# One target one-hot in four moves from VectorE to ScalarE in the third pass of a graph network

## What was changed

In the third pass ScalarE now makes the low one-hot of the first tile of each group: the distance |iota - low| of 784 columns into `far`, a view of the idle buffer `ldist`, and then max(0, 1 - distance) into `low3`. VectorE makes three instead of four. ScalarE therefore waits for the `low3` buffer to come free, as VectorE does. As it now names one of four `low3` buffers, its loop is written over four groups instead of two.

```diff
+            far = ldist[:, 0:2, :].rearrange("p a n -> p (a n)")
+
-            def masks3(g, b):
+            def masks3(g, m):
 
                 if not first(g, 1):
                     eng.wait_ge(s_mask[2], g)
                 for u in range(TILE_G):
                     last = act(dist[:, u * P:(u + 1) * P], k16[:, K_H32:K_H32 + P], ACT.Abs,
                                bias=d_hi4[:, tile(g, u)], scale=-1.0)
+                last = act(far, k16[:, K_IOTA:K_IOTA + LO4], ACT.Abs, bias=d_lo4[:, tile(g, 0)], scale=-1.0)
                 last.then_inc(s_dif[2], 1)
                 eng.wait_ge(s_dif[2], g + 1)
-                act(high[b][:, :], dist[:, :], ACT.Relu, bias=1.0, scale=-1.0).then_inc(s_mask[2], 1)
+                act(high[m % 2][:, :], dist[:, :], ACT.Relu, bias=1.0, scale=-1.0)
+                if isinstance(g, int) and g == 2:
+                    eng.wait_ge(s_tab, 16 * (1 + C8))
+                if not first(g, 4):
+                    eng.wait_ge(s_scat[2], g - 2)
+                act(low3[m][:, 0, :], far, ACT.Relu, bias=1.0, scale=-1.0).then_inc(s_mask[2], 1)
...
-            def two3(g):
-                casts3(g, 0)
-                masks3(g + 1, 1)
-                casts3(g + 1, 1)
-                masks3(g + 2, 0)
+            def four3(g):
+                for m in range(4):
+                    casts3(g + m, m % 2)
+                    masks3(g + m + 1, (m + 1) % 4)
             masks3(0, 0)
-            two3(0)
-            with eng.Fori(1, STEPS - 1) as i:
-                two3(2 * i)
+            four3(0)
+            with eng.Fori(1, TURNS) as i:
+                four3(4 * i)
...
-                for u in range(TILE_G):
+                for u in range(1, TILE_G):
                     v.tensor_scalar(low3[m][:, u, :], k16[:, K_IOTA:K_IOTA + LO4], d_lo4[:, tile(g, u)], None, ALU.is_equal)
```

## What the kernel has to compute

```python
def _rgcn_layer(x, src, dst, edge_type, W, root, bias):
    out = x @ root + bias
    x_src = x[src]
    for r in range(W.shape[0]):                    # 8 relations
        mask = (edge_type == r).astype(x.dtype)
        s = segment_sum(x_src * mask[:, None], dst, num_segments=x.shape[0])
        cnt = segment_sum(mask, dst, num_segments=x.shape[0])
        agg = s / clip(cnt, 1.0)[:, None]
        out = out + agg @ W[r]
    return out
h = relu(_rgcn_layer(x, src, dst, edge_type, W1, root1, b1))      # 16 -> 32, the third pass
h = _rgcn_layer(h, src, dst, edge_type, W2, root2, b2)            # 32 -> 16, the fourth pass
```

## Baseline

| what | before |
| --- | --- |
| time, median of three | 4108.84 us |
| the profiled execution: its time, its span | 4096.99 us, 4094.9 us |
| busy over the whole span: TensorE, VectorE, ScalarE, GpSimd | 3671.8, 3692.1, 3152.4, 2911.6 us |
| busy in 2900 to 3200 us, inside the third pass: TensorE, VectorE, ScalarE, GpSimd | 294.30, 237.28, 150.93, 230.29 of 300 us |
| granted TensorE clock there | 1.00 |
| third pass's gathers on GpSimd: shortest, median | 940, 1019 ns |
| first and last of them start at | 2392.9, 3319.4 us |
| in 2600 to 3200 us: VectorE waits for gathered rows (L1428) | 113.7 us, 66 times |
| in 2600 to 3200 us: ScalarE waits before the second cast (L941) | 241.1 us, 131 times |
| in 2600 to 3200 us: ScalarE waits before the first cast (L939) | 51.5 us, 16 times |

### Its profile

One profiled execution on the slowest core, in us unless ns is written; L12 is line 12 of the kernel. 1 busy time (PEld: TensorE's weight loads), 2 busy tenths in 40 slices (PEclk: granted clock), 3 DMA queues, 4 the chain that ended last, 5 costly groups with the idle time before them and its releaser, 6 DMA issues.

```text
span 4094.9 us, 87412 instructions
## 1 busy us (share of the span) xinstructions
PE 3671.8 (90%) x22345; PEld 2253.2 (55%) x22428; DVE 3692.1 (90%) x10417; ACT 3152.4 (77%) x7710; POOL 2911.6 (71%) x2900
## 2 busy tenths in 40 slices
PE   7999999999997777677677779999999989999997
PEld 5777777777775333333333335555555545555554
DVE  9999999999998999999999978778887779999997
ACT  7999999999996798888888835455554547777776
POOL 7666666666663777777777747777777757777776
PEclk9999999999998899999988989999999999999999
DMA  3222222222221122121121221111111121212121
GB/s 70 46 44 45 45 45 45 45 45 45 45 45 38 36 41 40 40 42 39 41 40 40 41 49 19 19 20 20 20 19 19 19 36 29 29 27 30 27 29 17
DMA packets 221490, 146.71 MB, mean 36 GB/s; under 512 B 71098, under 2 KB 220686, under 8 KB 221296
## 3 DMA queue, kind: packets, MB, share of 16 engines
q0 software_dynamic: 92544, 37.95, 10.5%
q1 hardware_dynamic: 96448, 81.09, 7.7%
q10 hardware_dynamic: 32432, 26.95, 2.2%
HBM read 113.63 MB, written 32.12 MB: 36 GB/s over the span
## 4 chain that ended last, share of the span: by engine, by line
POOL 43%; PE 32%; issue 15%; DVE 7%; DMA 2%; DVEq 0%; ACT 0%; SPq 0%; POOLq 0%; ACTq 0%
POOL rows L421 30%; PE PS L479 20%; POOL rows L463 14%; PE PS L506 6%; PE PS L495 2%; PE PS L484 2%; PE PS L650 1%; DMA rows<-y_d,cidx_i 1%; DVE prod L1192 1%; DVE ysb L1468 1%; DVE stk L1176 1%; DVE msg L1334 1%; DVE ysb L1478 0%; DVE prod L1417 0%; DMA y_d<-ysb 0%
## 5 line engine op out<-in xcount | busy, mean ns | idle before, releaser
L479 PE MATMUL PS<-low,stk 128*116 128x392 bf16 (+1 forms) x7272 | 1409.6, 343 | 276.5 <-DVE stk L1176 276.3
L479 PEld LDWEIGHTS PS<-low,stk 128*116 128x116 bf16 (+1 forms) x7272 | 817.0, 123 | 729.4 <-DVE stk L1176 379.0
L421 POOL DMA_INDIRECT rows<-in_x,ysb x808 | 847.7, 1049 | 406.0 <-DVE prod L1192 217.7
L421 POOL DMA_INDIRECT rows<-row_d,ysb x808 | 790.2, 978 | 299.5 <-issue 244.7
L421 POOL DMA_INDIRECT rows<-y_d,cidx_i x708 | 712.0, 1006 | 261.3 <-issue 211.8
L463 POOL DMA_INDIRECT rows<-y_d,cidx_i x568 | 558.7, 984 | 197.0 <-issue 173.0
L1192 DVE TENSOR_TENSOR prod<-PS,rows 128x640 f32<-128x640 f32 x808 | 626.7, 817 | 23.2 <-PE PS L506 3.6
L1176 DVE TENSOR_TENSOR stk<-high,part 128x464 bf16<-128x464 bf16 (+1 forms) x1212 | 461.7, 408 | 0.2
L798 ACT ACTIVATE ldist<-k,s_lo 128x392 bf16<-128x392 f16 x808 | 436.0, 610 | 9.8 <-DVE ysb L1105 1.3
L650 PE MATMUL PS<-low,stk 128*128 128x392 bf16 x2448 | 420.7, 330 | 22.4 <-DVE stk L1478 22.2
L650 PE MATMUL PS<-ysb 128*128 128x392 bf16 x2400 | 410.5, 329 | 6.0 <-DVE ysb L1478 5.7
(11 more groups left out here) (250 smaller groups left out, 6614.0 us busy)
## 6 DMA issues: line engine op xcount, KB each, us to landing
hid_d<-hids ACTq DMA_DIRECT2D x404, 64.0 KB
hids<-hid_d SPq DMA_DIRECT2D x202, 128.0 KB
attr<-in_attr SPq DMA_DIRECT2D x202, 112.0 KB
rows<-y_d,cidx_i POOLq DMA_INDIRECT x1276, 2.4
rows<-in_x,ysb POOLq DMA_INDIRECT x808
rows<-row_d,ysb POOLq DMA_INDIRECT x808
key_r<-srow_d SPq DMA_DIRECT2D x85, 128.0 KB, 3.2
hi_r<-srow_d SPq DMA_DIRECT2D x85, 128.0 KB, 3.2
```

What stands on the lines that cost most here:

```text
L421: eng.indirect_dma_start(rows[r][:, u * (width + room) + room:(u + 1) * (width + room)], None, table, bass.IndirectOffsetOnAxis(idx[:, g * ...
L479: last = mm(PS[0:cols, ACC + half, 0:LO8], stk[b][:, part_, u * cols:(u + 1) * cols], low[b][:, u, half * LO8:(half + 1) * LO8], start=Fal ...
```

## Forecast, written ahead of the run

The prediction took GpSimd's gathers to bound the third pass, with VectorE's relief off the path. A gain of 6 us and a leak of 0 to 10 us about cancel, giving 4108 us, range 4092 to 4136 us.

## Timing with the edit

Run time went up by 0.8%.

The changed kernel takes 4141.33 us, the median of six runs (4137.12 to 4143.54), against 4107.23 us for the kernel before in the same comparison: a ratio of 1.008 with a 95% interval of 1.007 to 1.009. It is 34 us slower, and above the forecast range.

What follows compares the result with a forecast made beforehand.

Steps and rivals of the forecast that it cites:

- The gathers set the third pass: Third pass: GpSimd sets the pace, its 460 gathers taking 461.1 us and issue gaps 140.2 us of a 600 us stretch.
- With less bfloat16 work beside them the gathers get shorter, 6 us in all: Third pass: a seventh less bfloat16 work on VectorE shortens gathers by 0.25 us a turn of eight groups, 6 us in all.
- ScalarE and VectorE form a ring of 4.3 us that just fits: Third pass: ScalarE-VectorE loop grows from 2.72 to about 4.3 us; a turn takes 35.8 us against 36.6 for the gathers.
- The leak of 0 to 10 us: Third pass: with ring slack under 1 us a turn, some lost time leaks, 0 to 10 us over 25 turns.
- The slow side of the forecast, 4139 us: Third pass: ring needs 0.25 us more per group, a turn 37.8 us, 30 us over 25 turns; slower had chance 0.37.

Runs made afterwards that it cites:

- double pause: The changed kernel with ten waiting-only instructions in VectorE's program in each third-pass group, about 0.8 us a group: 4123.02 us, 1.0035 of the kernel before.

## Review

### Why the prediction was wrong

**The main cause, which the forecast put at nothing: VectorE's fourth-pass loop came to lie badly in the instruction stream.** Of 34 us lost, 25 have nothing to do with the one-hots. By taking 42 instructions out of VectorE's program in the third pass the change moved the loop of the fourth pass, 338 instructions, to another place. In each of the seven turns that its jump back begins, VectorE then stood still twice, for 2.1 and 2.3 us in the mean, and the instruction queue moved 36 more packets of 8 KB (0.66 against 0.37 MB), about five for each of these turns. With 42 instructions that only wait for a condition long met in the place of those taken out, the changed kernel went from 4141.3 to 4116.6 us, and the gaps and packets went. With the loop of the kernel before begun 214 instructions later, 256 behind its start in the changed kernel, that kernel went from 4106.7 to 4130.0 us, with the same gaps. So the place of the loop is shown as the cause.

The way by which the place costs time is not shown in full. What the traces show is that the gaps go with packets of the instruction queue: in each of the 14 gaps of the changed kernel's loop one packet of 8 KB starts, within 0.6 us of the gap's start, and the 14 gaps of the kernel before with its loop moved and the seven of the double pause have one each as well. In a turn with gaps five or six such packets start, in one without them none or one. That VectorE stands still for want of its instructions would fit this, but it is my estimate, and no run shows which starts of the loop are bad: one 42 instructions earlier than in the kernel before and one 214 later gave the same two gaps a turn, one 38 later gave one (2.2 us). The step of the forecast that failed stands apart from this: it summed the third pass alone and held the fourth for untouched, with no term for it, and nothing in the profile before showed that the loop's place mattered. Without this loss the time, 4116.6 us, would have lain in the forecast range.

**The gathers set the third pass: right, to the microsecond.** In the kernel before, the changed one and five of the six experiments, the third pass from first to last gather was the sum of the gathers' times plus 214.4 to 214.6 us, whatever ScalarE and VectorE did. Only with a double pause on VectorE did 11 us come on top, where GpSimd had to wait for a buffer.

**"With less bfloat16 work beside them the gathers get shorter, 6 us in all": wrong sign.** They got 12.7 us longer. The estimate took the stretch of a gather to be in proportion to how much bfloat16 work VectorE does. The runs showed that it depends on when that work falls. VectorE often waits for a gather to land before it starts a group (66 times in 600 us before), and gathers start every 1.3 us, so the two keep step. Before, VectorE's three products began mostly 0.8 or 1.1 us after the start of a gather, which then took 1.05 us; one one-hot less put them at 0.4 us in a third of the cases counted, and four in five of those gathers took 1.26 us. In nearly every turn of eight groups another gather, which started between the second and the third product, took 1.56 us. VectorE's relief alone, with ScalarE left as it was, cost 12 us (4118.3 us). A pause of 0.4 us on VectorE in place of the one-hot, with no work in it, brought the changed kernel, its fourth-pass loop back in place, from 4116.6 to 4104.9 us. So when VectorE's operations fall made the loss, and not how many they are. By what way VectorE's operations stretch a gather isn't shown: the traces have gathers of 0.94 to over 1.5 us beside them, by when these start, and no run here tells which step of the gather it is.

**"ScalarE and VectorE form a ring of 4.3 us that just fits": right, and it was the wrong thing to fear.** The ring runs from ScalarE's first cast through VectorE's rest, the second cast and the masks to the next first cast. It measured 4.28 us, the new steps 0.93 and 0.84 us (0.93 and 0.85 forecast). VectorE's wait for ScalarE's first cast rose from 1.4 to 69 us in 600, with no cost that a run shows. ScalarE's two steps added to the kernel before, with VectorE's four one-hots kept, brought the same wait to 74 us and made the kernel 15 us faster (4091.5 us). The gathers took 701.0 us in sum, against 712.0: more of them fell where VectorE's products leave a gather at 0.94 us. The leak of 0 to 10 us that the forecast set down for the ring wasn't found.

**The slow side of the forecast, 4139 us, lay near the measured 4141 by chance.** It was to come from the ring, 0.25 us a group, and it stood outside the forecast's own range, which ended at 4136. None of the loss came from there: 25 us were the loop's place, and about 10 the gathers' rhythm.

What stays open: why products that begin 0.47 us into a gather stretched it by 0.24 us in the changed kernel, every time, while those 0.03 us earlier, and those at 0.1 or 0.6 us, didn't; why with the pause on VectorE most gathers with that start stayed at 1.06 us; and why 20 gathers with the products at 1.0 us were stretched as well, to 1.24 us in the mean.

### What to carry to other kernels

A change that takes instructions out of or puts them into an engine's program moves every loop behind it. Where a loop of some hundred instructions stands there, look in the profile after for gaps without a cause that come back once a turn and for more packets on the instruction queue; a few instructions ahead of the loop that only wait for a condition long met tell at once (here 42 took both gaps away). The distance of the move doesn't foretell the loss: here moves by 42 back and 214 forward gave two gaps a turn, and one by 38 forward one. Where GpSimd's gathers set the pace, read the sum of their times and not the other engines' load: work or idle time moved on VectorE can lengthen them or shorten them by up to 2% (701.0 to 725.7 us against 712.0) through its timing alone, so that relief may cost and extra work may pay.

### What the hardware showed that was not expected

- A loop of 338 instructions ran with no gap where it began in the kernel before, and with gaps of 2.0 to 2.5 us at others: two a turn when it began 42 instructions earlier (or 214 later) than in the kernel before, one a turn (2.2 us) when it began 38 later.
- A gather of 128 rows took 0.94 us at the quickest and often 1.02 beside VectorE's bfloat16 operations; 64 gathers of the changed kernel's third pass took 1.26 us and 22 took 1.5 us or more. A difference of 0.03 us in when VectorE's products start (0.44 or 0.47 us after the gather) went with 1.02 or 1.26 us: in the changed kernel, the same with its fourth-pass loop back in place, and the one with VectorE's relief alone, all of 144 gathers with the later start took over 1.2 us and none of 51 with the earlier.
- An instruction on VectorE that only waits for a condition long met takes about 83 ns (42 of them left a gap of 3.5 us, 38 of 3.2 us).
